# Layer 0 projections with four eviction buffers and shared low halves, and layer 1 ropes of tiles 2 to 7 in one run

### What is the reference?

```python
h = _layernorm(x) * (1 + ca) + sa
x = x + ga * _L0_attn_ref(h, wq, bq, wkv, bkv, wo)   # 16 query heads, 4 key/value heads, width 128, causal
h = _layernorm(x) * (1 + cb) + sb
x = x + gb * _L0_ffn_ref(h, ...)                     # 128 experts mixed from 8 basis experts, and a shared one
h = _layernorm(x) * (1 + ca1) + sa1
x = x + ga1 * _L1_attn_ref(h, Wq, bq, Wk, bk, Wv, bv, Wo, bo)
h = _layernorm(x) * (1 + cb1) + sb1
x = x + gb1 * _L1_ffn_ref(h, ...)                    # 8 experts, top 2, and a shared one
# _L0_attn_ref: q = x@wq + bq + pe;  k, v = split(x@wkv + bkv);  k = k + pe;  softmax(q k^T / sqrt(128), causal) v @ wo
# _L1_attn_ref: q, k, v of 16 heads of width 16; q and k are rotated (rope);
#   scores = einsum('bshd,bstd->bsht', q, k): within a token, head against head; softmax; weighted v; @ Wo.T + bo
```

### Which lines change?

Layer 0: value and key blocks alternate; their evictions use four buffers (`kv_tmp`), and so do the queries' (`q_tmp`, in the space of the key/value weights). POOL makes the value low halves, DVE the key ones, one block later. The layer norm's statistics come in two parts, and the first two blocks are projected among the last norms. Layer 1: the ropes of tiles 2 to 7 come after the expert steps of tiles 8 and 9 in one run with the first softmax between them, and the DMA order on SP changes.

```diff
-        q_tmp = [tmp[:, 1, :], bvB[:, :]]
+        NTMP = 4
+        q_tmp = [wkv_region[:, b * 512:(b + 1) * 512] for b in range(NTMP)]
+        kv_tmp = [slot(0, 1)[:, 512:1024], slot(1, 2)[:, 512:1024], tmp[:, 0, :], tmp[:, 1, :]]
...
-        proj = [("k", g, n) for n in (0,) for g in range(NG)] + [("v", i, 0) for i in range(NT // 2)]
-        proj += [("k", g, 1) for g in range(NG)] + [("v", i, 0) for i in range(NT // 2, NT)]
+        proj = [(kind, n * NG + g if kind == "v" else g, n) for n in range(2) for g in range(NG) for kind in ("v", "k")]
         NKV = len(proj)
+        WQ_AT = [5, 7, 9, 11]
+        EARLY_KV = {5: 0, 6: 1}
...
-        EARLY = {5: [0], 6: [1], 7: [2], 8: [3, 4], 9: [5]}
+        EARLY = {5: [0], 6: [1], NT: [2], NT + 1: [3]}
...
         @block.sync
...
             sp.wait_ge(pair_used, 5 * NT)
             clear(2, ZV[0])
+            sp.wait_ge(basis_sum, NT)
+            clear(3, ZV[1])
             write_heads(1)
             queries_in(1)
             keys_in(sp, 1)
-            sp.wait_ge(basis_sum, NT)
-            clear(3, ZV[1])
             values_in(0)
             write_heads(2)
             queries_in(2)
             values_in(1)
-            values_in(2)
             write_heads(3)
             queries_in(3)
+            values_in(2)
             values_in(3)
...
         @block.gpsimd
...
-            pool.wait_ge(var_ready, 1)
-            g.tensor_tensor(rstd0[:, :], ve0[:, :], mhalf[:, :], ALU.pow).then_inc(rstd_ready, 1)
+            pool.wait_ge(var_first, 1)
+            g.tensor_tensor(rstd0[:, 0:4], ve0[:, 0:4], mhalf[:, 0:4], ALU.pow).then_inc(rstd_first, 1)
+            wkv_low(0)
+            pool.wait_ge(var_ready, 1)
+            g.tensor_tensor(rstd0[:, 4:8], ve0[:, 4:8], mhalf[:, 4:8], ALU.pow).then_inc(rstd_ready, 1)
+            wkv_low(1)
...
+            for m in range(NKV):
+                kind, a, b = proj[m]
+                if m in WQ_AT:
+                    wq_low(WQ_AT.index(m))
+                if kind == "v":
+                    pool.wait_ge(tmp_used, m + 1)
+                    g.tensor_tensor(v_hl[:, 1, a, :], kv_tmp[m % NTMP], v_hl[:, 0, a, :], ALU.subtract) \
+                        .then_inc(vlo_ready, 1)
...
         @block.scalar
...
-                if t == NT + 1:
-                    exp1(0)
+            packed_high(4)
+            exp1(0)
+            packed_high(5)
             turned_high(0)
+            packed_high(6)
+            packed_high(7)
             exp1(1)
+            keys_in(act, 2)
             heads_out(0)
-            keys_in(act, 2)
-            packed_high(NT - 2)
-            packed_high(NT - 1)
             turned_high(1)
+            keys_in(act, 3)
...
         @block.vector
...
+            def kv_out(m):
...
+                dve.wait_ge(proj_done, m + 1)
+                if m >= NTMP and proj[m - NTMP][0] == "v":
+                    dve.wait_ge(vlo_ready, values_made(m - NTMP + 1))
                 bank = psS[:, m % 4, :]
                 if kind == "k":
-                    v.scalar_tensor_tensor(out=tmp[:, m % 2, :], in0=bank, scalar=bk[:, a:a + 1],
+                    v.scalar_tensor_tensor(out=kv_tmp[m % NTMP], in0=bank, scalar=bk[:, a:a + 1],
...
+                if m >= 1 and proj[m - 1][0] == "k":
+                    kv_low(m - 1)
+            for i in range(2, NT + 2):
...
+                if i - 2 in EARLY_KV:
+                    kv_out(EARLY_KV[i - 2])
...
-                if m - NKV >= 2:
-                    dve.wait_ge(q_lo, m - NKV - 1)
+                if m - NKV >= NTMP:
+                    dve.wait_ge(q_lo, m - NKV - NTMP + 1)
...
-                if t == NT + 1:
-                    softmax1(0)
+            queries_and_keys(4)
+            rotated_heads(4)
+            softmax1(0)
+            queries_and_keys(5)
+            rotated_heads(5)
             turned_low(0)
+            for u in (6, 7):
+                queries_and_keys(u)
+                rotated_heads(u)
             softmax1(1)
             heads_out(0)
-            for u in (NT - 2, NT - 1):
-                queries_and_keys(u)
-                rotated_heads(u)
...
         @block.tensor
...
-                if t == NT + 1:
-                    head_scores(0)
+            queries_and_keys(4)
+            values(4)
+            head_scores(0)
+            queries_and_keys(5)
+            values(5)
             turn(0)
+            for u in (6, 7):
+                queries_and_keys(u)
+                values(u)
             head_scores(1)
             weigh_values(0)
-            for u in (NT - 2, NT - 1):
-                queries_and_keys(u)
-                values(u)
```

More of the change, by code:

```diff
@@ L114, in build_program @@
         wo_stage = pt_region[:, 2 * KE * 6 * E:8192].rearrange("p (b h n) -> p b h n", b=2, h=4)
-        modrow = xn[:, :, :].rearrange("p a n -> p (a n)")
+        modrow = tmp[:, 1, :]
         def slot(a, b):
@@ L217, in build_program @@
         rstd_ready = sem("rstd_ready")
+        var_first = sem("var_first")
+        rstd_first = sem("rstd_first")
         xn_ready = sem("xn_ready")
@@ L360, in build_program, with values_made @@
             chunk_end.append((chunk_end[-1] if u else 0) + len(chunks(unit(u)[0])))
-        proj = [("k", g, n) for n in (0,) for g in range(NG)] + [("v", i, 0) for i in range(NT // 2)]
-        proj += [("k", g, 1) for g in range(NG)] + [("v", i, 0) for i in range(NT // 2, NT)]
+        proj = [(kind, n * NG + g if kind == "v" else g, n) for n in range(2) for g in range(NG) for kind in ("v", "k")]
         NKV = len(proj)
+        WQ_AT = [5, 7, 9, 11]
+        EARLY_KV = {5: 0, 6: 1}
+        def values_made(m):
+            return sum(kind == "v" for kind, _, _ in proj[:m])
         proj += [("q", h, n) for n in range(2) for h in range(HQ)]
@@ L567, in _, with wkv_low @@
             link(g.memset(half[:, :], 0.5))
-            pool.wait_ge(var_ready, 1)
-            g.tensor_tensor(rstd0[:, :], ve0[:, :], mhalf[:, :], ALU.pow).then_inc(rstd_ready, 1)
-            for k in range(KE):
+            pool.wait_ge(var_first, 1)
+            g.tensor_tensor(rstd0[:, 0:4], ve0[:, 0:4], mhalf[:, 0:4], ALU.pow).then_inc(rstd_first, 1)
+            def wkv_low(k):
                 pool.wait_ge(wkv_hi, k + 1)
@@ L573, in _, with wq_low @@
                     .then_inc(wkv_lo, 1)
-            for c in range(4):
+            wkv_low(0)
+            pool.wait_ge(var_ready, 1)
+            g.tensor_tensor(rstd0[:, 4:8], ve0[:, 4:8], mhalf[:, 4:8], ALU.pow).then_inc(rstd_ready, 1)
+            wkv_low(1)
+            def wq_low(c):
                 cs_ = slice(c // KE * 1024, c // KE * 1024 + 1024)
@@ L582, in _ @@
                 g.tensor_tensor(q_hl[:, 4 * nn:4 * nn + 4, 1, h, :],
-                                q_tmp[m % 2].rearrange("p (t n) -> p t n", t=4),
+                                q_tmp[m % NTMP].rearrange("p (t n) -> p t n", t=4),
                                 q_hl[:, 4 * nn:4 * nn + 4, 0, h, :], ALU.subtract).then_inc(q_lo, 1)
@@ L658, in _ @@
                     packed_low(u)
-            for u in (NT - 2, NT - 1):
+            for u in range(4, NT):
                 packed_low(u)
@@ L717, in _ @@
             for m in range(NKV):
-                if m in (6, 8, 10, 12):
-                    wq_high((m - 6) // 2)
+                if m in WQ_AT:
+                    wq_high(WQ_AT.index(m))
                 kind, a, b = proj[m]
@@ L722, in _ @@
                 if kind == "k":
-                    s.activation(k_hl[:, 0, a, b * 512:(b + 1) * 512], tmp[:, m % 2, :], ACT.Copy, scale=SCALE0) \
+                    s.activation(k_hl[:, 0, a, b * 512:(b + 1) * 512], kv_tmp[m % NTMP], ACT.Copy, scale=SCALE0) \
                         .then_inc(tmp_used, 1)
                 else:
-                    s.activation(v_hl[:, 0, a, :], tmp[:, m % 2, :], ACT.Copy).then_inc(tmp_used, 1)
+                    s.activation(v_hl[:, 0, a, :], kv_tmp[m % NTMP], ACT.Copy).then_inc(tmp_used, 1)
             for m in range(2 * HQ):
@@ L729, in _ @@
                 act.wait_ge(q_ready, m + 1)
-                s.activation(q_hl[:, 4 * nn:4 * nn + 4, 0, h, :], q_tmp[m % 2].rearrange("p (t n) -> p t n", t=4),
+                s.activation(q_hl[:, 4 * nn:4 * nn + 4, 0, h, :], q_tmp[m % NTMP].rearrange("p (t n) -> p t n", t=4),
                              ACT.Copy).then_inc(q_hi, 1)
@@ L885, in _ @@
             turned_high(2)
-            keys_in(act, 3)
             heads_out(2)
@@ L968, in _, with statistics @@
             v.tensor_copy(csB[:, :, :], cth[:, :].unsqueeze(2).to_broadcast([P, 4, P])).then_inc(cond_rows, 1)
-            for i in range(NT):
+            def statistics(i):
                 dve.wait_ge(loaded["xa" if i < 4 else "xb"], 16)
@@ L973, in _ @@
                 link(v.bn_aggr(mv[:, i, :], st[:, i % 2, :]))
-            v.tensor_scalar(ve0[:, :], mv[:, :, 1], LN_EPS, None, ALU.add).then_inc(var_ready, 1)
+            for i in range(4):
+                statistics(i)
```

(72 more changed lines are left out.)

### What did one profiled run look like?

The page is one execution under the profiler, slowest core; times in us unless marked ns, Lnnn a source line. Parts: engine busy times, 40 slices in busy tenths (PEclk is TensorE's granted clock), DMA queues, the critical chain, the costliest instruction groups (busy, mean ns, idle before and its releaser), DMA issues.

```text
span 718.1 us, 12011 instructions
## 1 busy us (share of the span) xinstructions
PE 573.5 (80%) x4251; PEld 368.7 (51%) x4296; DVE 509.6 (71%) x1154; ACT 370.9 (52%) x775; POOL 191.5 (27%) x191
## 2 busy tenths in 40 slices
PE   2866896888898898898989879879763635689997
PEld 1322343666565545444545448767543534557675
DVE  5776766778878988799989844567783726556664
ACT  2443343766666877688789722543322211654342
POOL 3033776444444000011011201344531200440000
PEclk8799998899999999999999999989975657789999
DMA  8500000000001667888999984500377760000000
GB/s 316 204 1 0 31 29 13 1 2 1 1 2 52 119 112 169 156 151 149 195 163 178 155 191 142 235 1 1 65 189 188 105 46 1 0 1 9 16 11 27
DMA packets 173276, 61.51 MB, mean 86 GB/s; under 512 B 161265, under 2 KB 168737, under 8 KB 172449
## 3 DMA queue, kind: packets, MB, share of 16 engines
q1 hardware_dynamic: 164768, 60.22, 37.6%
q10 hardware_dynamic: 8448, 0.53, 1.0%
HBM read 29.27 MB, written 4.19 MB: 47 GB/s over the span
## 4 chain that ended last, share of the span: by engine, by line
PE 40%; DVE 28%; ACT 9%; issue 8%; DMA 6%; POOL 4%; SPq 4%; DVEq 0%; ACTq 0%; POOLq 0%
PE psS L1463 22%; PE psM L1463 5%; PE psO L1463 5%; PE psT L1463 4%; DMA pt_region<-q_region 3%; POOL q_region L582 2%; DVE q_region L1135 2%; PE psT L1579 2%; DVE negmax L1118 2%; PE psT L1881 1%; SPq L521 1%; ACT q_region L791 1%; DVE wkv_region L1153 1%; ACT wq_region L781 1%; DVE q_region L1245 1%
## 5 line engine op out<-in xcount | busy, mean ns | idle before, releaser
L1463 PE MATMUL psS<-k_region,q_region 128*128 128x512 bf16 (+5 forms) x889 | 168.2, 325 | 16.4 <-POOL q_region L582 5.3
L1463 PEld LDWEIGHTS psS<-k_region,q_region 128*128 128x128 bf16 x896 | 86.7, 102 | 70.0 <-issue 10.9
L781 ACT ACTIVATE wq_region<-psS,negmax 128x128 f32<-128x128 f32 (+7 forms) x128 | 94.8, 740 | 49.5 <-DVE negmax L1118 48.5
L1118 DVE TENSOR_REDUCE negmax<-psS 128x1 f32<-128x128 f32 (+7 forms) x128 | 96.4, 753 | 20.3 <-PE psS L1463 18.6
L1135 DVE SCALAR_TENSOR_TENSOR q_region<-wq_region,rinv,q_region 128x640 bf16<-128x640 f32 (+3 forms) x64 | 72.6, 1136 | 8.0 <-ACT q_region L791 8.0
L791 ACT ACTIVATE q_region<-wq_region,rinv 128x640 bf16<-128x640 f32 (+3 forms) x64 | 62.7, 982 | 6.8 <-DMA pt_region<-q_region 6.8
L1463 PE MATMUL psS<-q_region 128*128 128x256 bf16 (+1 forms) x672 | 62.7, 247 | 3.2 <-issue 3.2
L619 POOL TENSOR_TENSOR wq_region<-wq_region,rinv 128x128 f32<-128x128 f32 (+3 forms) x64 | 46.0, 722 | 47.3 <-DVE rinv L1128 47.3
L1463 PEld LDWEIGHTS psS<-q_region 128*128 128x128 bf16 x672 | 52.9, 100 | 10.0 <-issue 3.4
L1463 PE MATMUL psO<-pt_region,v_region 128*128 128x512 bf16 x200 | 54.3, 383 | 1.7 <-DMA pt_region<-q_region 0.9
L1463 PE MATMUL psS<-hT,wq_region 128*128 128x512 bf16 x187 | 43.3, 380 | 5.7 <-DVE tmp L1052 3.5
(11 more groups left out here) (244 smaller groups left out, 1105.6 us busy)
## 6 DMA issues: line engine op xcount, KB each, us to landing
q_region<-in_zeros SPq DMA_DIRECT2D x2, 2048.0 KB, 7.8
pt_region<-in_zeros SPq DMA_DIRECT2D x2, 2048.0 KB, 10.1
q_region<-in_wq SPq DMA_DIRECT2D x1, 2048.0 KB, 12.8
pt_region<-in_wo SPq DMA_DIRECT2D x4, 512.0 KB, 10.4
k_region<-in_w SPq DMA_DIRECT2D x2, 792.0 KB, 6.5
pt_region<-in_wmod SPq DMA_DIRECT2D x1, 1536.0 KB, 15.9
packed_heads<-wq_region SPq DMA_DIRECT2D x2, 768.0 KB, 3.8
q_region<-packed_heads SPq DMA_DIRECT2D x48, 32.0 KB, 2.5
```

What stands on the lines that cost most here:

```text
L781: s.activation(probs[:, u % 4, 0:w], psS[:, 2 * (u % 2):2 * (u % 2) + 2, :] .rearrange("p a n -> p (a n)")[:, 0:w], ACT.Exp, bias=negmax[: ...
L1118: v.tensor_reduce(negmax[:, u % 4:u % 4 + 1], psS[:, 2 * (u % 2):2 * (u % 2) + 2, :] .rearrange("p a n -> p (a n)")[:, 0:w], AX.X, ALU.max ...
L1463: return te.matmul(out_, lhsT=lhsT, rhs=rhs, start=start, stop=stop)
```

### How fast was the old version?

| | |
|---|---|
| time, median of 3 runs | 720.47 us (719.99 to 724.41) |
| profiled execution: its own time, and its span | 720.13 us, 718.1 us |
| granted TensorE clock, mean | 0.916 |
| PE busy | 573.5 us (80%) |
| DVE busy | 509.6 us (71%) |
| ACT busy | 370.9 us (52%) |
| POOL busy | 191.5 us (27%) |
| chain that ended last | PE 40%, DVE 28%, ACT 9%, issue 8%, DMA 6%, POOL 4%, SPq 4% |

### Did it help?

The kernel now needs 2.5% less time.

| | before | after |
|---|---|---|
| time, median of the runs | 720.23 us (718.26 to 724.41) | 702.32 us (698.72 to 706.92) |
| profiled execution: its own time, and its span | 720.13 us, 718.1 us | 698.72 us, 696.9 us |
| ratio of the times | | 0.9745, 95% interval 0.9707 to 0.9783 |
| PE, DVE, ACT, POOL busy | 573.5, 509.6, 370.9, 191.5 us | 572.1, 503.1, 369.8, 201.4 us |

The account below looks back on a forecast made before the run. Layer 0 projections were taken as bound first by evictions, then by PE. Ending them at 101 instead of 123.0 us gives 22 us, less 2 us for POOL and DVE, layer 1 zero: 700 us, range 692 to 708.

Parts of the forecast that it names:

- DVE's wait for ScalarE bounds the key and value stretch: Layer 0 projections: DVE idles 0.69 us per block for ScalarE; next eviction 2.1 us later, sixteen turns 34 us or more.
- PE sets the pace once that wait is gone: Layer 0 projections after the change: 48 products at 1.35 us, 64.8 us, plus five modulations at 1.88 us, 9.4 us.
- the tail of low halves: End of layer 0's projections: the tail on ScalarE and POOL takes about 3 us.
- the start: First layer 0 product: some 3 us earlier, at about 21.7 us, as normalisation starts after four tiles' statistics.
- the sum: Layer 0 projections: products, modulations, transposes and tail from about 21.7 us end at 101 us, instead of 123.0 us.
- DVE and POOL slowing each other: Layer 0 projections: 2 us taken off the 22 us gain for this, leaving 20 us.
- moving value low halves to POOL is part of the gain: Layer 0 key and value projections: value low halves go to POOL; no separate size given.
- four query buffers give a few us: Layer 0 query stretch: PE has little idle time there, so four buffers gain only a few us.
- layer 0's attention passes the gain on: Layer 0: all its attention waits for the last query low half, so the 22 us counts.
- layer 1 comes to zero, give or take 5 us: Layer 1: ropes of tiles 6 and 7 leave the tail, but a head write is slowed; zero, give or take 5 us.
- the second clear would slow the head write instead of the value load: Layer 1 DMA order: the second clear moves ahead of a head write, slowing that instead of the 9.76 us value load.

### Why was the prediction nearly right in its time, and where its steps missed?

Main cause: in the key and value projections of layer 0, DVE used to wait 0.69 us for ScalarE's high half before each low half; now it evicts the next block in that time. Putting only the next eviction ahead of the low half in the old kernel, with its two buffers and all low halves on DVE, cut that stretch from 38.94 to 29.55 us, where the whole change has 29.32 us; PE's waits for DVE there fell from 13.2 to 4.3 us in both, and the time by a ratio of 0.9898 (0.9857 to 0.9939). Beside it stand an earlier first eviction (27.59 to 23.43 us, read from the traces and not tested by itself) and two more query buffers (a query stretch of 56.52 us with two, 52.23 us with four). These sum to the 18.07 us by which layer 0's attention starts earlier: 9.62 + 4.16 + 4.29.

- **The time.** Forecast 700 us in a range of 692 to 708, measured 702.32 us. With the layer 0 part alone the ratio was 0.9767, with the whole change 0.9745.
- **That DVE's wait for ScalarE bounds the key and value stretch: right**, as the reordered old kernel shows.
- **That PE sets the pace once that wait is gone: wrong in the key and value stretch.** This is the step that failed. 16 products of 1.35 us would be 21.6 us; the stretch took 29.32 us, because DVE and POOL hold each other up. Beside POOL's subtractions four of the eight key low halves took 1.05 to 2.27 us instead of 0.69, and two casts of DVE 1.18 and 2.05 us instead of 0.22 and 0.23: 7.7 us more in all. A value and key pair took 3.65 us, and PE, which runs up to four blocks ahead, waited 4.3 us for DVE. This is read from the rows; in every kernel that was run POOL subtracted the query weights' low halves in this stretch. From the first product to PE's last query product it took 80.2 us (20.56 to 100.71) where 76.2 were forecast, and the tail of low halves 4.3 us instead of 3; the start was 1.1 us better than forecast. So the first scores came 4.1 us later than the sum (104.98 against 100.9 us); the forecast had taken off 2 us for DVE and POOL slowing each other, about half of that.
- **That moving value low halves to POOL is part of the gain: true, but small.** The prediction gave it no size. With them back on DVE the stretch was 31.10 us, against 29.10 to 30.29 us with them on POOL: 1 to 2 us, from single executions. Four key and value buffers give nothing: with two the first scores came at 105.15 us, with four at 104.98.
- **That four query buffers give a few us: right**, 4.3 us (with two in the changed kernel the query stretch was again 56.52 us), and no more, since PE is busy 47.0 of 52.3 us there after the change.
- **That layer 0's attention passes the gain on: right as a size.** From its first scores to the first head write of layer 1 it took 387.15 us before and 387.57 us after; single executions of the kernels with parts of the change, which leave that work as it is, took 387.65 to 390.57 us, so a single trace shows this only to within some 3 us. By the medians, the layer 0 part alone took 16.6 us off the time for 17.0 us of earlier scores.
- **That layer 1 comes to zero, give or take 5 us: right as a size.** With the layer 1 part alone the ratio was 0.9983 (0.9949 to 1.0016); from layer 1's first head write to the end of its weighted values single executions took 83.83 to 88.14 us with the new order, 87.34 to 89.10 us with the old. The forecast that the second clear would slow the head write instead of the value load is seen in the rows: the value load fell from 9.76 to 4.46 us, and the loads behind that write started 4.5 to 8.7 us after it, where it was 3.4 to 3.6 us. What share of this the rope order has was not tested by itself.

The Trainium skill, "SBUF — State Buffer", section "Who interferes with whom", says that a DVE instruction with two SBUF inputs contends with a POOL instruction that reads SBUF, and that their shared ports are an exclusive lock. The traces agree: low halves (two SBUF inputs) go from 0.69 to 2.17 us behind POOL, evictions (one of their two tensors in PSUM) stay at 0.68 to 0.75 us beside it. By that rule the 12 subtractions on POOL, 19.0 us in that stretch, could not be had for free beside DVE's low halves.

The Trainium skill, "DMA: Bandwidth & Descriptors", section "Queues, rings and completion order", says that the DMAs issued by one engine share a row of rings whose descriptors are consumed in order. The traces are in line with it: a head write issued 7.6 to 9.3 us behind two 2 MB clears, themselves 0.5 us apart, held its readers until 13.5 to 16.3 us after the second one's issue; behind one such clear, in the kernel before, the readers started 9.8 us after it.

### What carries over to other kernels?

On an engine that works in order, look first for a step that waits for another engine's answer to its own last step, and put the next item's work into that gap before adding buffers or moving work: two lines moved gave 9.5 of the 18.1 us by which attention starts earlier, and 6.2 us of the time. Before giving work to POOL, count which of DVE's instructions beside it read two SBUF operands or cast from SBUF to SBUF, since in these traces those added up with POOL's time instead of running beside it. After taking a wait away, work the new pace out from all engines that share something, not only from the next busiest one.

### What did the runs show of the hardware?

Casts of a 128x128 float32 tile by DVE, 0.22 and 0.23 us before, took 1.18 and 2.05 us after, when POOL's subtractions ran at the same time: the slowing is not only for instructions with two SBUF inputs. The rows of before, then of after:

```profile
26.43 0.22 DVE L1020 CAST ident_b<-ident 128x128 bf16<-128x128 f32 x1
26.68 0.23 DVE L1022 CAST mask_b<-mask_f 128x128 bf16<-128x128 f32 x1
```

```profile
30.66 1.18 DVE L1093 CAST ident_b<-ident 128x128 bf16<-128x128 f32 x1
...
31.72 2.12 POOL L596 TENSOR_TENSOR wq_region<-q_region,wq_region 128x1024 bf16<-128x1024 f32 x1
31.88 2.05 DVE L1095 CAST mask_b<-mask_f 128x128 bf16<-128x128 f32 x1
```

Executions of one kernel differed by up to 9.9 us (714.78 to 724.68 us over ten runs), so a layer 1 effect of 1 to 2 us can't be settled with ten.
